# The node row joins the projection in PSUM, and ScalarE copies the bank out

## The diff under test

VectorE no longer adds `xf` to the bank. A matmul with the identity adds `xf` into the bank, between bias and projection, and ScalarE copies the bank to `On`, in its program right after the copy to `HT`. The semaphores keep their names and counts; `on_ready` is now raised by ScalarE.

```diff
@@ ScalarE, nodes(t)
                         await_unit(eng, turned, t, 4)
                         await_free(eng, proj_ready, t, 4)
                         eng.activation(HT[:, t.slot(4)], pT[t.slot(4, 2)][:, :], ACT.Copy).then_inc(ht_ready, 1)
+                    if t.has(6, NT):
+                        await_unit(eng, proj_ready, t, 6)
+                        await_slot_free(eng, rows_stored, t, 6)
+                        eng.activation(On[:, t.slot(6)], pO[t.slot(6, 2)][:, :], ACT.Copy).then_inc(on_ready, 1)
                     if t.has(3, NT):
                         deviation(eng, t, n_)
@@ VectorE, nodes(t)
-                    if t.has(6, NT):
-                        await_unit(eng, proj_ready, t, 6)
-                        await_slot_free(eng, rows_stored, t, 6)
-                        eng.tensor_tensor(On[:, t.slot(6)], n_.xf[:, t.slot(6)].rearrange("p j d -> p (j d)"),
-                                          pO[t.slot(6, 2)][:, :], ALU.add).then_inc(on_ready, 1)
                     if t.has(2, NT):
                         plus_x(eng, t, n_)
@@ TensorE, nodes(t)
                         eng.matmul(o[:, :], ones[:, :], bh[:, :, :].rearrange("o j d -> o (j d)"),
                                    start=True, stop=False, skip_group_check=True)
+                        eng.matmul(o[:, :], ident[:, :], n_.xf[:, t.slot(5)].rearrange("p j d -> p (j d)"),
+                                   start=False, stop=False, skip_group_check=True)
                         for g in range(4):
```

## What the kernel has to compute

```python
h = jnp.maximum(_layernorm(x, axis=-1), 0.0)
x = x + _L0_gnn_ref(h, edge_index, ...)        # ends in a batch norm: scale and shift of y
h = jnp.maximum(_layernorm(x, axis=-1), 0.0)
proj = h @ W_kernel + W_bias                   # split in h, Q, K, V
...
nodes = proj_h + segment_sum(eta * value_edges, receivers)
x = x + nodes
```

## Where the time went without the edit

| what | us |
|---|---|
| median of three runs | 3551.49 |
| the profiled execution, its own time | 3549.84 |
| its span in the trace | 3548.1 |
| VectorE busy, whole span | 3071.6 (87%) |
| TensorE busy, whole span | 2925.2 (82%) |
| ScalarE busy, whole span | 1850.2 (52%) |

### Profiler output for the unedited kernel

How to read it: one execution, slowest core, us unless ns; L and a number is a source line. 1 busy time by engine, 2 the same in 40 slices (tenths; PEclk the granted TensorE clock), 3 DMA queues, 4 the chain that set the end, 5 groups by cost and what they waited for, 6 DMA issues and landing times. The chain is left out here.

```text
span 3548.1 us, 54112 instructions
## 1 busy us (share of the span) xinstructions
PE 2925.2 (82%) x13746; PEld 1452.8 (41%) x13746; DVE 3071.6 (87%) x4798; ACT 1850.2 (52%) x3876; POOL 2259.5 (64%) x1964
## 2 busy tenths in 40 slices
PE   5778999999999999699999999466666468888887
PEld 0003444444444444334444444244444234444444
DVE  8998999999999999656656565799998779999997
ACT  5665655655656656334455555233332356666665
POOL 6777787777787777767400000688888776655555
PEclk9999999999999999899999999788888789999998
DMA  7783222232222222164433333466666444444442
GB/s 231 246 248 99 76 79 78 75 79 78 75 79 78 75 75 69 47 189 132 120 113 108 112 109 107 148 199 200 200 200 192 136 128 139 139 139 139 139 139 81
DMA packets 365772, 451.81 MB, mean 127 GB/s; under 512 B 98903, under 2 KB 200518, under 8 KB 365622
## 3 DMA queue, kind: packets, MB, share of 16 engines
q10 hardware_dynamic: 178946, 258.12, 23.2%
q1 hardware_dynamic: 123956, 133.04, 12.1%
q0 software_dynamic: 62720, 58.88, 7.9%
HBM read 287.27 MB, written 167.99 MB: 128 GB/s over the span
## 5 line engine op out<-in xcount | busy, mean ns | idle before, releaser
L407 POOL DMA_INDIRECT Gr<-in_x,gidx x784 | 905.9, 1156 | 253.3 <-issue 224.9
L1248 POOL DMA_INDIRECT Gr<-y_rows,gidx x392 | 495.3, 1263 | 620.6 <-DMA gidx<-in_src_groups 501.4
L1259 POOL DMA_INDIRECT out_rows<-Oe,sidx x392 | 429.4, 1095 | 260.2 <-ACT Oe L1323 165.2
L941 ACT ACTIVATE R<-ps,b1c 128x512 f32<-128x512 f32 x294 | 202.9, 690 | 345.6 <-PE ps L1052 329.5
L417 POOL DMA_INDIRECT z_rows<-Os,oidx x224 | 264.8, 1182 | 75.2 <-issue 67.4
L1052 PE MATMUL ps<-XT,w 64*128 64x512 f32 x1176 | 293.5, 617 | 0.0
L990 DVE TENSOR_SCALAR R<-ps,b1c 128x512 f32<-128x512 f32 x294 | 220.5, 750 | 80.7 <-PE ps L1052 75.5
L555 ACT ACTIVATE HT<-ps 128x512 f32<-128x512 f32 x98 | 58.5, 597 | 436.7 <-PE ps L473 434.7
L1041 PE MATMUL ps<-R,w 128*64 128x512 f32 x1176 | 284.8, 605 | 1.2 <-ACT R L941 0.7
L463 PE MATMUL ps<-B,sel 128*128 128x512 f32 x392 | 195.0, 620 | 105.4 <-DVE B L738 105.3
L650 DVE TENSOR_TENSOR_SCAN GM<-ps,GM,PR 128x512 f32<-128x512 f32 x194 | 245.4, 1265 | 0.0
(11 more groups left out here) (200 smaller groups left out, 7430.2 us busy)
## 6 DMA issues: line engine op xcount, KB each, us to landing
X_nodes<-in_x ACTq DMA_DIRECT2D x196, 256.0 KB, 3.0
X_edges<-x_ends ACTq DMA_DIRECT2D x196, 256.0 KB, 2.7
z_rows<-hn ACTq DMA_DIRECT2D x98, 256.0 KB, 2.1
x_ends<-Gr SPq DMA_DIRECT2D x98, 256.0 KB, 2.1
Zt<-z_rows SPq DMA_DIRECT2D x98, 256.0 KB
y_rows<-Y SPq DMA_DIRECT2D x98, 256.0 KB, 2.1
Y_nodes<-y_rows ACTq DMA_DIRECT2D x98, 256.0 KB, 3.2
out_rows<-On ACTq DMA_DIRECT2D x98, 256.0 KB, 2.0
```

The costliest lines, as they stand in the source:

```text
L407: eng.indirect_dma_start(out=Gr[:, t.slot(), 2 * g + side, :], out_offset=None, in_=a["x"], in_offset=bass.IndirectOffsetOnAxis(ap=gidx[:, ...
L941: eng.activation(R[:, t.slot(1, 2), 0, k], pH[2 * k][:, :], ACT.Relu, bias=b1c[:, k:k + 1]).then_inc(relu_a, 1)
L1248: eng.indirect_dma_start(out=Gr[:, i % RING, g, :], out_offset=None, in_=y_rows, in_offset=bass.IndirectOffsetOnAxis(ap=gidx[:, EU - 1 - i ...
L1259: eng.indirect_dma_start(out=out, out_offset=bass.IndirectOffsetOnAxis(ap=sidx[:, i, g:g + 1], axis=0), in_=Oe[:, i % RING, g, :], in_offs ...
```

## Timing with the edit

New time over old: 1.0392, so slower.

The changed kernel takes 3691.36 us (median of four runs, 3685.1 to 3699.1) against 3551.84 us for the kernel before: 139.5 us more, a ratio of 1.0392 with a 95% interval of 1.0376 to 1.0407. The profiled execution took 3685.1 us, with a span of 3683.3 us against 3548.1.

What follows compares the result with a forecast made beforehand. VectorE was taken to set the node pass's pace, busy 99.3 of each 100 us. 1.6 us more over some 94 tiles, +150, less 49.5 hidden, gave +100, 3652 us; a lower TensorE clock made it 3655, range 3630 to 3685.

Steps and rivals of the forecast that it cites:

- VectorE would stand still in every tile: Node pass: VectorE idles from hn to xf each step, waiting for ScalarE's copy to On; about 2.6 to 2.8 us, formerly 0.60.
- The length of one step: Node pass, per tile: 4.85 us less VectorE's 0.60 slot gives 4.25; plus 2.1 and 0.1 gives 6.45, 1.6 more.
- the clock's term: TensorE in the node pass: turning up to 0.2 us longer at a low clock; total moved from 3652 to 3655 us.
- the identity matmul fits into TensorE's idle time: TensorE in the node pass: the added matmul that puts xf into the bank fits idle time; no time counted for it.
- The sum: Whole kernel: 1.6 us over some 94 tiles is +150 us; less 49.5 hidden, +100 us, 3652 us.
- What is hidden: Edge pass: its 49.5 us wait for scatters, issued after the last gather at 2849.3 us, vanishes as the node pass ends later.
- The strongest way to no change: Node pass: xf not held, step 4.25 us, ending 60 us sooner; gathers keep 3551 us. Within 0.2% had chance 0.04.

## Afterwards

### Why the prediction was right in direction and too low in size

**The cause.** The forecast was that VectorE would stand still in every tile. The buffer of xf was freed by the write of On, which the change moved to ScalarE, behind a copy that waits for work which VectorE issues just before xf. This is the main cause of the outcome, and it is shown: with xf's buffer freed by the projection instead, and all work of the change left in, the kernel took 3524.17 us and not 3691.36. With the wait kept and ScalarE's two copies exchanged it took 3528.55 us.

**The length of one step.** The forecast gave 2.6 to 2.8 us from hn's start to xf's, and 6.45 us a tile. A step at the full clock (2.4 GHz) measured 2.62 and 6.47 us. The step before was taken as 4.85 us, a mean that the last four spacings pull down, in which the pipeline drains; the steady step was 4.92. So a full-clock step grew by 1.55 us, and not by the 1.6 of the forecast.

**The step that failed: the clock's term, and with it "the identity matmul fits into TensorE's idle time".** The forecast left 3 us, from 3652 to 3655, for a lower clock, and let the turning grow by up to 0.2 us. That stands for full-clock steps nearly all along, but the granted clock was 0.81 in the stretch from 2300 to 2720 us. Over the 93 spacings ahead of the last four the step averaged 6.82 us, which is 0.35 more than at the full clock: some 32 us in place of 3. This is read from the trace; no run changed the clock alone. At the half level (1.2 GHz) the bias pair took 2.04 us instead of 1.10 and the other matmuls of a tile grew likewise. TensorE can start that pair only after the copy to On, a wait that the forecast did not list, and where most of its work fell into the half level, as between 2500.30 and 2505.75 us, the projection ended nearly 1 us after hn was done (2504.79). That step took 7.24 us, and the longest 7.44. The matmul isn't guilty by itself. Added alone to the kernel before, it left the time at 3553.3 us against 3555.86. With it left out of the changed kernel the clock fell to 0.61, the turning took 1.11 us instead of 0.66, 0.45 more and not 0.2, and the mean of the same 93 was 6.83 us. What fails to fit is TensorE's part of the round at the half clock, with or without the matmul. VectorE's stall put TensorE's speed onto the path, where before VectorE's own work had hidden it: there, at a granted clock of 0.84, every one of the same 93 steps took 4.92 us.

**The sum.** The forecast counted 1.6 us for 94 tiles, 150 us; the node pass ended 2922.7 - 2742.5 = 180.2 us later. Of these, 144.2 us are the growth of 93 steps at the full clock (6 less than forecast), 32.4 the clock, and 3.6 the later first write of On (2275.4 against 2271.8). The last four spacings take 13.3 us in both kernels. From the last write of On to the last scatter it took 751.4 us, and 796.4 - 49.5 = 746.9 us in the kernel before with its wait taken off: 4.5 us more, whose cause no run singled out. So 144.2 + 32.4 + 3.6 - 49.5 + 4.5 gives the 135.2 us between the two spans (3683.3 - 3548.1), where 103.5 were forecast with the clock's 3, and the timed median lies 4 us above that, at 139.5.

**What is hidden.** The forecast took 49.5 us off, because the edge pass used to wait that long for scatters that GpSimd issues only behind its last gather. That held: the wait is absent after. With xf's buffer freed by the projection the edge pass again waited, 43.3 us, but the last gather came 36.2 us sooner than in the kernel before, and of the 30.3 us by which the node pass ended sooner 25.1 reached the last scatter.

**The other side.** The strongest way to no change was that the step falls to VectorE's 4.25 us, with the node pass ending 60 us sooner, and the gathers hold the edge pass until 2850 us all the same, at 3551 us. With xf freed by the projection, the step fell only to 4.50 us and the node pass ended 30.3 us sooner, and the gathers did not hold until 2850: the last one was issued at 2813.1 us instead of 2849.3, and the kernel was 0.9% faster than before. With ScalarE's two copies exchanged the node pass even ended 16.9 us later than in the kernel before, but the last gather was issued at 2786.0, and the kernel was 0.8% faster. The forecast had taken the gathers' pace as fixed, but it follows VectorE's load.

### What to carry to other kernels

When an operation moves to another engine, its semaphore moves too. List everyone who waits for it, buffer reuse included, and ask whether the new place in the new engine's program comes behind work that the waiter itself feeds. Free a buffer by the semaphore of its last reader (here the projection) and not by that of a later result. An engine that falls from 99% to 65% busy while no other takes over points to such a round trip. If TensorE is one of its stations, a lower clock lengthens the round at once: here 6.47 us at the full clock became 6.82 in the mean.

### What the runs showed of the hardware

**More work for TensorE, a higher clock.** With the same VectorE pace (684 instructions in 420 us), the granted clock was 0.84 without and 1.00 with the identity matmul in each tile. In the kernels where VectorE stalls for ScalarE's copy it was 0.61 without and 0.81 with it. This agrees with the Trainium skill, "TensorE: Matmul & The Clock Gate", section "What's actually happening", by which the throttled level is the default and activity releases it. Adding a matmul to an engine that idles can cost nothing, which 3553.3 us against 3555.86 us shows here.

**GpSimd's gathers slow down as VectorE fills up.** In the stretch from 2300 to 2720 us GpSimd issued its gathers back to back in every one of these kernels. With VectorE 417 of 420 us busy there were 257 of them, with 394 us 280, with 367 us 298, with 274 us 303 and 309. The DMA traffic does not order them: it was 200 GB/s with 257 gathers and with 298. In the changed kernel, of the 308 gathers that started in this stretch, none of the 123 that started while VectorE stood idle took over 1.03 us, and 24 of the other 185 took over 1.25. In the kernel before single ones last 1.49 to 1.51 us beside others of 1.01, as these lines of its timeline show:

```profile
2499.34 1.49 POOL L1248 DMA_INDIRECT Gr<-y_rows,gidx  x1 [0.30 <-issue]
2501.13 1.01 POOL L1248 DMA_INDIRECT Gr<-y_rows,gidx  x1 [0.30 <-issue]
2502.44 1.51 POOL L1248 DMA_INDIRECT Gr<-y_rows,gidx  x1 [0.30 <-issue]
```

The Trainium skill, "SBUF — State Buffer", section "SBUF: two separate sides", has VectorE and GpSimd share a pair of ports, which an operation of one locks against the other for the whole instruction; of VectorE only some forms of operation do so. The counts agree in direction; no run here shows which VectorE operation holds a gather up.
